# An LSTM over 256 steps with a residual: one TensorE loop over 64 groups of four steps

**Profiler page.** One profiled execution on the slowest core, in us unless ns is written; L12 is line 12 of the kernel. 1 busy time (PEld: TensorE's weight loads), 2 busy tenths in 40 slices (PEclk: granted clock), 3 DMA queues, 4 the chain that ended last, 5 costly groups with the idle time before them and its releaser, 6 DMA issues.

```text
span 546.2 us, 72152 instructions
## 1 busy us (share of the span) xinstructions
PE 476.9 (87%) x33419; PEld 416.6 (76%) x33419; DVE 312.9 (57%) x2239; ACT 255.2 (47%) x1600; POOL 0.7 (0%) x6
## 2 busy tenths in 40 slices
PE   8688888988888888888898888888988898889886
PEld 7577777777777777777777777777777777777775
DVE  1455556556565565656556565565556555655655
ACT  0145444444544454444544454455454544444443
POOL 0000000000000000000000000000000000000000
PEclk8779999999999999999999999999999999999999
DMA  8311111111111111111111111111111111111110
GB/s 257 105 35 34 41 39 44 44 35 39 43 44 43 29 53 34 43 40 43 44 33 53 31 44 44 41 43 34 46 41 39 43 35 48 34 43 43 38 43 22
DMA packets 44673, 25.76 MB, mean 47 GB/s; under 512 B 4972, under 2 KB 44124, under 8 KB 44636
## 3 DMA queue, kind: packets, MB, share of 16 engines
q1 hardware_dynamic: 44204, 23.85, 15.5%
q10 hardware_dynamic: 432, 1.57, 0.8%
HBM read 23.31 MB, written 2.10 MB: 47 GB/s over the span
## 4 chain that ended last, share of the span: by engine, by line
PE 56%; DVE 25%; issue 10%; ACT 7%; DMA 1%; SPq 0%; DVEq 0%
PE gates_ps L340 46%; DVE gates_ps L246 9%; DVE products L253 8%; PE proj_ps L371 7%; ACT gates L214 6%; DVE h L266 5%; DVE gates L246 2%; DMA b_in<-in_L_cond_b_dram 1%; PE turn_ps L328 1%; PE turn_ps L333 1%; DVE xproj L231 0%; ACT tanh_c L220 0%; PE gates_ps L403 0%; ACT tanh_o L217 0%; PE gates_ps L377 0%
## 5 line engine op out<-in xcount | busy, mean ns | idle before, releaser
L340 PEld LDWEIGHTS gates_ps<-h,wh 128*32 128x32 f32 x32768 | 320.9, 109 | 93.6 <-issue 79.5
L340 PE MATMUL gates_ps<-h,wh 128*32 128x32 f32 x32768 | 342.9, 199 | 50.7 <-DVE h L266 40.5
L253 DVE SCALAR_TENSOR_TENSOR products<-gates 128x16 f32<-128x16 f32 x512 | 89.2, 174 | 199.6 <-ACT gates L214 199.3
L214 ACT ACTIVATE gates<-gates_ps 128x24 f32<-128x24 f32 x512 | 97.6, 191 | 208.4 <-PE gates_ps L340 184.7
L371 PE MATMUL proj_ps<-xT,wx_piece 128*128 128x128 f32 x512 | 125.6, 328 | 10.4 <-issue 10.3
L220 ACT ACTIVATE tanh_c<-gates_ps 128x8 f32<-128x8 f32 x512 | 88.9, 175 | 23.2
L371 PEld LDWEIGHTS proj_ps<-xT,wx_piece 128*128 128x128 f32 x512 | 76.9, 189 | 26.4 <-issue 17.2
L246 DVE SCALAR_TENSOR_TENSOR gates_ps<-products 128x8 f32<-128x8 f32 x512 | 89.4, 175 | 8.8
L266 DVE SCALAR_TENSOR_TENSOR h<-tanh_o,tanh_c 128x8 f32<-128x8 f32 x512 | 85.4, 167 | 8.8 <-ACT tanh_c L220 0.7
L246 DVE SCALAR_TENSOR_TENSOR gates<-products 128x8 f32<-128x8 f32 x512 | 81.2, 159 | 0.0
L217 ACT ACTIVATE tanh_o<-gates_ps 128x16 f32<-128x16 f32 x256 | 46.9, 183 | 28.2 <-PE gates_ps L340 3.5
(11 more groups left out here) (41 smaller groups left out, 27.3 us busy)
## 6 DMA issues: line engine op xcount, KB each, us to landing
wx_piece<-in_L_cond_Wx_dram SPq DMA_DIRECT2D x256, 64.0 KB, 1.9
y<-in_x_dram SPq DMA_DIRECT2D x15, 128.0 KB
out_dram<-y SPq DMA_DIRECT2D x15, 128.0 KB
x_rows<-in_x_dram SPq DMA_DIRECT2D x14, 128.0 KB
wx<-in_L_cond_Wx_dram ACTq DMA_DIRECT2D x2, 512.0 KB, 4.6
wh<-in_L_cond_Wh_dram ACTq DMA_DIRECT2D x1, 512.0 KB, 6.7
wh<-in_L_cond_Wh_dram SPq DMA_DIRECT2D x1, 512.0 KB, 6.9
x_rows<-in_x_dram SPq DMA_DIRECT2D x3, 112.0 KB
```

Source lines behind the costliest of these rows:

```text
L214: nc.scalar.activation(gates[:, t % 2, c, 0:3 * N].rearrange("p (g n) -> p g n", n=N), preact(t, c, 3), ACT.Tanh, scale=0.25).then_inc(tan ...
L253: nc.vector.scalar_tensor_tensor(out=products[:, c, :], in0=g[:, 0:2 * N], scalar=1.0, in1=g[:, 2 * N:4 * N], op0=ALU.add, op1=ALU.mult).t ...
L340: last = nc.tensor.matmul(gates_ps[U * j:U * (j + 1), s % 2, part, W * third:W * (third + 1)], wh[:, c, col:col + U], h[:, c, :, :].rearra ...
```

**Starting point.**

| what | value |
|---|---|
| median time, three runs | 546.12 us |
| the profiled execution's own time | 548.15 us |
| its span | 546.2 us |
| TensorE matmul busy | 476.9 us (87%), 33,419 records |
| VectorE busy | 312.9 us (57%), 2,239 instructions |
| ScalarE busy | 255.2 us (47%), 1,600 instructions |
| recurrent matmuls, L340 | 32,768 records, 342.9 us busy |
| projection matmuls, L371 | 512 records, 125.6 us busy |
| chain that ended last | TensorE 56%, VectorE 25%, issue 10%, ScalarE 7% |
| granted TensorE clock over the span | 0.983 of full speed |

**Computes.**

```python
xW = einsum('ntd,dk->ntk', x, Wx) + b          # Wx (256, 1024)
def step((h, c), xw_t):
    a = xw_t + h @ Wh                          # Wh (256, 1024), h (8, 256)
    i, f, o = sigmoid(a[:, :H]), sigmoid(a[:, H:2*H]), sigmoid(a[:, 2*H:3*H])
    g = tanh(a[:, 3*H:])
    c = f * c + i * g
    h = o * tanh(c)
h, c start as cond_1024 and 0; the result is x + the h of all 256 steps
```

**Patch.** TensorE's loop becomes one loop of 64 groups of four steps, and x is transposed, projected and h is transposed in groups of 32 rows. In front of a step's matmuls stands the wait for h alone; the wait for the next seed stands behind them. Behind the first step of a group TensorE turns 32 rows of h and of x (the x with a matrix that has 2 on its diagonal), behind the other three it makes 24, 24 and 16 projection matmuls of 128x32 weights from a resident Wx. The bias is added for all eight pieces by one instruction per group. VectorE writes c once, to SBUF, where ScalarE's tanh reads it; before, it wrote it to PSUM and, by a second addition, to SBUF. The first half's gates are finished two matmuls (four records) earlier in the order of a step. x for the sum and the output move through a ring of four tiles of 32 rows. Ahead of the loop eight steps are projected, and the g columns of Wx are doubled once. After the loop the last four values of h take the same way as all others.

```diff
-    BLOCK = P // N
-    NBLK = T // BLOCK
 
     BODY = 4
-    TURNS = BLOCK // BODY
+    NW = T // BODY
     W = BODY * N
 
-    LEAD = 2
-    FIRST = BLOCK + LEAD
+    TICK = 16 // BODY
+
+    RING = 4
...
+    PIECES = [(I, 0), (F, 0), (G, 0), (I, 1), (F, 1), (G, 1), (O, 0), (O, 1)]
+    THIRD = {I: 0, F: 1, G: 2}
...
+        def turned_x():
+            return turn_ps[:, 0:NC * W]
+
+        def turned_h():
+            return turn_ps[0:NC * W, 2 * P:3 * P]
...
-            def load_window(w):
-                w = min(w, NBLK - 1)
-                t0 = BLOCK * w + LEAD
-                t1 = min(t0 + BLOCK, T)
-                sp.dma_start(x_rows[0:(t1 - t0) * N, :], x_steps[t0:t1]).then_inc(x_rows_loaded, 16)
-
-            def load_piece(i):
-                m, c = divmod(i % (NM * NC), NC)
-                sp.dma_start(wx_piece[i % BODY][:, :], Wx[P * c:P * (c + 1), P * m:P * (m + 1)]
-                             ).then_inc(piece_loaded[i % BODY], 16)
-
+            def load_rows(w):
+                w = min(w, NW - 1)
+                sp.dma_start(x_rows[:, :], x_steps[BODY * w:BODY * (w + 1)]).then_inc(x_rows_loaded, 16)
+
+            def load_y(w):
+                r, turn = w % RING, w // RING
+                if turn:
+                    sp.wait_ge(y_stored[r], 16 * NC * turn)
+                for c in range(NC):
+                    sp.dma_start(y[W * c:W * (c + 1), r, :], window_rows(x_steps, w, c)).then_inc(y_loaded[r], 16)
+
+            def store(w):
+                sp.wait_ge(y_ready, w + 1)
+                for c in range(NC):
+                    sp.dma_start(window_rows(out_steps, w, c), y[W * c:W * (c + 1), w % RING, :]
+                                 ).then_inc(y_stored[w % RING], 16)
+
...
+            load_rows(2)
+            load_y(0)
+            for i in range(NW):
+                sp.wait_ge(x_turned, i + 1)
+                if i + 1 < NW:
+                    load_rows(i + 3)
+                if i > 1:
+                    store(i - 2)
+                if i + 1 < NW:
+                    load_y(i + 1)
+            store(NW - 2)
+            store(NW - 1)
...
                 at = N * ((t - 1) % BODY)
                 nc.scalar.copy(gates_ps[:, t % 2, :, 0:3 * W].rearrange("p r (g w) -> p r g w", w=W)[:, :, :, at:at + N],
-                               projected(t).rearrange("p (r g n) -> p r g n", r=3, g=3)).then_inc(gates_seeded, 1)
-
-            def keep_h(group):
-                for c in range(NC):
-                    act.wait_ge(h_ready[c], BODY * (group + 1) + 1)
-                if group % TURNS == TURNS - 1:
-                    act.wait_ge(h_turned, group // TURNS + 1)
-                at = BODY * ((group + 1) % TURNS)
-                nc.scalar.copy(hist[:, :, at:at + BODY, :].rearrange("p c t n -> p c (t n)"),
-                               h[:, :, :, :].rearrange("p c t n -> p c (t n)")).then_inc(hist_ready, 1)
-
+                               xproj[t // BODY % 2][:, t % BODY, :].rearrange("p (r g n) -> p r g n", r=3, g=3)
+                               ).then_inc(gates_seeded, TICK)
+
+            def keep_h(w):
+                for c in range(NC):
+                    act.wait_ge(h_ready[c], TICK * (BODY * (w + 1) + 1))
+                act.wait_ge(h_turned, w + 1)
+                nc.scalar.copy(hist[:, :, :].rearrange("p c r -> p (c r)"),
+                               h[:, :, :, :].rearrange("p c t n -> p (c t n)")).then_inc(hist_ready, 16)
+
...
                     act.wait_ge(c_ready[c], t + 1)
-                    nc.scalar.activation(tanh_c[:, c, :], c_ps(t, c), ACT.Tanh, scale=0.5).then_inc(tanh_c_done[c], 1)
+                    nc.scalar.activation(tanh_c[:, c, :], gates[:, (t + 1) % 2, c, 3 * N:4 * N], ACT.Tanh, scale=0.5
+                                         ).then_inc(tanh_c_done[c], 1)
+            keep_h(NW - 1)
...
+            def copy_proj(w, ps, width, at):
+                nc.vector.tensor_tensor(xproj[w % 2][:, :, 0:NM * N].rearrange("p t (m n) -> p m t n", n=N),
+                                        ps[:, 0:NM * width].rearrange("p (m w) -> p m w", w=width)[:, :, at:at + W]
+                                        .rearrange("p m (t n) -> p m t n", n=N),
+                                        bias[:, :].unsqueeze(2).unsqueeze(3).to_broadcast([P, NM, BODY, N]), ALU.add
+                                        ).then_inc(xproj_ready, 1)
+
+            def add_x(w):
+                dve.wait_ge(h_turned, w + 2)
+                dve.wait_ge(y_loaded[w % RING], 16 * NC * (w // RING + 1))
+                nc.vector.scalar_tensor_tensor(out=y[:, w % RING, :], in0=turned_h(), scalar=0.5, in1=y[:, w % RING, :],
+                                               op0=ALU.mult, op1=ALU.add).then_inc(y_ready, 1)
 
...
                 def new_c(c):
                     dve.wait_ge(products_done[c], t + 1)
-                    add_up(c, c_ps(t, c)).then_inc(c_ready[c], 1)
-
-                def keep_c(c):
-                    add_up(c, gates[:, (t + 1) % 2, c, 3 * N:4 * N]).then_inc(c_kept, 1)
+                    nc.vector.scalar_tensor_tensor(out=gates[:, (t + 1) % 2, c, 3 * N:4 * N], in0=products[:, c, N:2 * N],
+                                                   scalar=0.5, in1=products[:, c, 0:N], op0=ALU.mult, op1=ALU.add
+                                                   ).then_inc(c_ready[c], 1)
 
                 def hidden(c):
                     dve.wait_ge(tanh_c_done[c], t + 1)
                     nc.vector.scalar_tensor_tensor(out=h[:, c, t % BODY, :], in0=tanh_o[:, c, :], scalar=1.0,
                                                    in1=tanh_c[:, c, :], op0=ALU.add, op1=ALU.mult
-                                                   ).then_inc(h_ready[c], 1)
+                                                   ).then_inc(h_ready[c], TICK)
 
                 multiply(0)
                 new_c(0)
                 multiply(1)
-                keep_c(0)
                 new_c(1)
                 hidden(0)
-                keep_c(1)
                 hidden(1)
...
+            for i in range(NW):
+                for s in range(BODY):
+                    step(BODY * i + s)
+                    if s == 0:
+                        dve.wait_ge(x_turned, i + 1)
+                        nc.vector.tensor_copy(xT[:, :, :].rearrange("p c r -> p (c r)"), turned_x()).then_inc(xT_ready, 16)
+                    if s == 2 and i:
+                        add_x(i - 1)
+                    if s == 3:
+                        dve.wait_ge(proj_done, i + 2)
+                        copy_proj(i + 2, proj_ps, W, 0)
+            add_x(NW - 1)
 
+            def turn_h():
+                for c in range(NC):
+                    last = nc.tensor.matmul(turned_h()[W * c:W * (c + 1), :], hist[:, c, :], ident[:, :],
+                                            start=True, stop=True, skip_group_check=True)
+                last.then_inc(h_turned, 1)
+
             def turn_x():
                 for c in range(NC):
-                    last = nc.tensor.transpose(turn_ps[:, P * c:P * (c + 1)], x_rows[:, P * c:P * (c + 1)], ident[:, :])
+                    for j in range(NJ):
+                        last = nc.tensor.matmul(turned_x()[U * j:U * (j + 1), W * c:W * (c + 1)],
+                                                x_rows[:, P * c + U * j:P * c + U * (j + 1)], twice[0:W, 0:W],
+                                                start=True, stop=True, skip_group_check=True)
                 last.then_inc(x_turned, 1)
 
-            def turn_h():
-                for c in range(NC):
-                    last = nc.tensor.transpose(turn_ps[:, H_AT + P * c:H_AT + P * (c + 1)],
-                                               hist[:, c, :, :].rearrange("p t n -> p (t n)"), ident[:, :])
-                last.then_inc(h_turned, 1)
-
-            def recur(s, c, part, q, to, third):
-                for j in range(NJ):
+            def recur(s, c, part, q, to, third, j0=0, j1=NJ):
+                for j in range(j0, j1):
                     col = HID * q + P * to + U * j
                     last = nc.tensor.matmul(gates_ps[U * j:U * (j + 1), s % 2, part, W * third:W * (third + 1)],
                                             wh[:, c, col:col + U], h[:, c, :, :].rearrange("p t n -> p (t n)"),
                                             start=False, stop=(c == NC - 1), skip_group_check=True)
                 return last
 
-            def step(k, turn, s):
-                t = BLOCK * k + BODY * turn + s
-                pe.wait_ge(gates_seeded, t + 1)
-                pe.wait_ge(h_ready[0], t + 1)
+            def project(m, moving, width):
+                q, to = PIECES[m]
+                for c in range(NC):
+                    for j in range(NJ):
+                        col = HID * q + P * to + U * j
+                        last = nc.tensor.matmul(proj_ps[U * j:U * (j + 1), width * m:width * (m + 1)], wx[:, c, col:col + U],
```

(234 more changed lines are left out.)

38 lines of the change are left out of this document (5 added, 33 removed).

**Effect.** Slower: a run takes 8.8% more time than it did.

The changed kernel takes 595.12 us (median of four runs, 594.27 to 595.51), the kernel before 546.5 us beside it: a ratio of 1.0884, 95% interval 1.0861 to 1.0907. It is slower by 48.6 us, far outside the predicted range.

The account below looks back on a forecast made before the run. The prediction took the chain through one time step, TensorE first, as the bound. Its sum was 546.1 - 6.8 - 3 + 5 + 2.5 - 3 = about 541 us, range 531 to 549.

Parts of the forecast that it names:

- The strongest way to the other side: Turns and waits behind each group's first step overrun by 0.25 us instead of 0.08, 16 us in all: 552 us.
- Block edges: Between blocks of 16 steps: fifteen edges, each costing 0.45 us extra, go away, saving about 6.8 us.
- the start: Before the loop: two bias copies instead of sixteen and half the projection columns give back about 3 us.
- The tanh of c from SBUF: In each step's chain: reading SBUF adds about 15 ns, of which some 10 show, 2.5 us over 256 steps.
- the single wait: Before each step's matmuls: saves a hundredth or two of the 0.14 us after h, about 3 us in all.
- the changed order of the matmuls: Within a step: finishing the first half two matmuls earlier only feeds the shorter tail; no term in the sum.

**Why the prediction was wrong.**

**The main cause.** The changed kernel has SyncE issue five small transfers per group of four steps (32 rows of x, two halves of x for the sum, two halves of the output), 320 in all, and in the loop all of them behind the turn of x, so that they fall across the second and third step of a group. Each holds up TensorE's stream of small matmuls: these two steps take 2.23 and 2.58 us, and 2.02 each when GpSimd issues the same transfers. With GpSimd's issues the kernel's span is 551.0 us instead of 593.1, that is 42.1 of the 46.9 us by which the span grew. In the loop alone it is more. From the first step's start to the last one's the changed kernel takes 571.4 us, and with GpSimd's issues 526.3, so SyncE's issues cost 45.1 us; GpSimd's run gives 3 us of it back behind the last step, which lies 9.5 instead of 6.5 us ahead of the end. The first and the last step of the changed kernel, then of the one with GpSimd's issues:

```profile
15.24 1.34 PE L317 MATMUL gates_ps<-h,wh 128*32 128x32 f32 x128 [2.52 <-ACT gates_ps L183]
586.60 1.35 PE L317 MATMUL gates_ps<-h,wh 128*32 128x32 f32 x128 [0.22 <-DVE h L244]
15.28 1.34 PE L318 MATMUL gates_ps<-h,wh 128*32 128x32 f32 x128 [2.52 <-ACT gates_ps L184]
541.54 1.35 PE L318 MATMUL gates_ps<-h,wh 128*32 128x32 f32 x128 [0.22 <-DVE h L245]
```

With four of the five left out the time is 560.0 us; with five such loads added to the old kernel, whose TensorE program stays as it was, the time rises from 547.5 to 600.6 us.

**The step that failed.** The prediction added up matmuls, waits and instructions of VectorE and ScalarE, and did not count the transfers at all; so they stood in its sum at nothing, without a reason. The old kernel already showed a price: its rare transfers of x rows and of output, which go by the same row order, lie beside steps whose 128 records mostly take 1.36 to 1.42 instead of 1.31 us. Its timeline has one such pair:

```profile
297.32 1.40 PE L340 MATMUL gates_ps<-h,wh 128*32 128x32 f32 x128 [0.20 <-DVE h L266]
297.52 0.59 SPq L166 DMA_DIRECT2D out_dram<-y  x1
```

There were two of these per 16 steps; now there are twenty. At the 0.09 us of this pair, 320 issues come to an estimated 29 us, more than the 5 us that the prediction hoped to gain. (One step in 16, the thirteenth of a block, takes 1.37 us without such a transfer beside it.)

Without this loss the change would still have gained nothing: with GpSimd's issues the kernel took 552.8 us, the old one beside it 547.5. A second term, the step's own length, is below.

**The strongest way to the other side, as the prediction named it,** was that the turns of h and x and their waits behind the first step of a group overrun, for which its sum had 5 us. They do not: that step takes 2.02 us like the fourth. The 5 us were not needed, and the loss lay in the two steps behind.

**Block edges and the start: right.** The 0.45 us at each of the fifteen block edges are gone, 6.8 us, and the first step begins at 15.24 instead of 18.44 us, 3.2 us against 3 forecast. The second figure is from one execution each and partly luck: in the other runs of the changed kernel the first step begins at 12.87 to 15.28 us.

**The tanh of c from SBUF and the single wait: right in kind, wrong in size, and two things were missed.** The prediction had 2.5 us more for a slower tanh and 3 us less for the single wait. In the old kernel tanh of c takes 175 ns from PSUM; in the new one it takes 203 ns from SBUF, 28 more where 15 were estimated. In front of a step far more is saved than the hundredth or two forecast: from the end of h to the first matmul it was 0.14 us, and is 0.05. (The loop's counting became simpler with the single wait; which of the two saves it was not tried.) The old kernel's timeline around one h:

```profile
280.48 0.44 ACT L220 ACTIVATE tanh_c<-gates_ps 128x8 f32<-128x8 f32 x2
280.54 0.17 DVE L246 SCALAR_TENSOR_TENSOR gates_ps<-products 128x8 f32<-128x8 f32 x1
280.69 0.17 DVE L266 SCALAR_TENSOR_TENSOR h<-tanh_o,tanh_c 128x8 f32<-128x8 f32 x1
```

and the chain of the new one, piece by piece (start us, us):

```profile
305.76 0.17 DVE gates L238
305.93 0.01 issue
305.94 0.02 DVEq L243
305.96 0.04 issue
306.00 0.18 DVE h L244
```

The matmuls follow at 306.22 us. But ahead of h stands a piece "DVEq", the wait for tanh of c as an instruction of its own, and then 0.04 us more. In the old kernel no such piece stands there: h starts at 280.69 us, before the second c ends (280.71). The one difference in the instruction is that h's semaphore now counts by four instead of by one. That this causes the separate wait is read from the two traces, and was not run by itself. From the start of tanh of c to that of h it was 0.21 us (280.48 to 280.69) and is 0.30 (305.70 to 306.00). The chain goes through the second c, which ends at 305.93, and not through tanh, which ends at 305.90; so most of the 0.09 us is the separate wait, and the slower tanh hardly shows. So the gain in front of the matmuls was spent ahead of h.

An undisturbed step takes 2.02 instead of 1.97 us all the same, some 12 us over 256 steps. This is TensorE's own part: the 128 records of a step take 1.35 instead of 1.31 us, also with GpSimd's issues, and tanh of o follows them at the same distance as before (0.06 and 0.07 us). The prediction had the changed order of the matmuls down at nothing. Whether this order or the place of the second wait among the matmuls makes the 0.04 us was not tried.

**The sum with the measured sizes:** 546.2 - 6.8 - 3.2 + 12 + 45.1 = 593.3 us, against a span of 593.1.

**What did not explain it.** With 8 instead of 32 moving columns in the projections the kernel took 591.8 us, with half as many projection matmuls 588.8 us, and with the loop begun two steps later the same two steps stayed slow (604.3 us). So neither the projections' array time, nor their number, nor the place in the loop is the cause.

The Trainium skill's page "SBUF — State Buffer", section "SBUF: two separate sides", says that engine ports and DMA ports cannot contend with each other. The run with GpSimd's issues agrees with it: the same bytes moved and the step stayed at 2.02 us. The Trainium skill's page "DMA: Bandwidth & Descriptors", sections "Issuing engine by pattern" and "Terms", says that descriptors of transfers from SyncE are made by hardware and those from GpSimd by software. No run here shows what in SyncE's issue reaches TensorE, the issue itself or the making of its descriptors.

**What to carry to other kernels.**

Where a chain of small matmuls has no slack, count the transfers that another engine issues beside it, not only their bytes, and look whether the matmul rows beside an issue are longer than the others: 1.40 against 1.31 us was in the first trace. Cutting a transfer into smaller groups multiplies the issues; if they must be many, try them from another engine (here GpSimd) or in a stretch where TensorE waits (not tried here), and measure. When the waits or the counting of a semaphore change, look at both engines: here 0.09 us were saved in front of the matmuls and 0.09 us appeared ahead of h, with a wait that had become an instruction of its own.

**What the runs showed of the hardware that was not expected.**

- An issue of a row-ordered transfer by SyncE thins TensorE's records, 0.2 to 0.4 us behind the issue's end, at a full granted clock and with hardly any DMA traffic in the stretch. In the changed kernel's trace, from 60 to 540 us, 164 issues have recurrent records running all the while from 0.15 to 0.45 us behind their end; behind 163 of them two neighbouring records begin more than 40 ns apart. The price is some 0.14 us (45.1 us for the 313 issues of the loop) to 0.17 us (53.1 us over 320 added). Issued by GpSimd, the same transfers left TensorE's dense steps at 2.02 us, with such a gap behind 2 of 108 issues.
- Not every transfer does it: the old kernel's 64 KB loads of pieces of Wx, one per step and issued by SyncE in 0.33 us, leave no such gap behind any of 221 issues in the same stretch, and the steps that run then have records of 1.31 us. What in a transfer makes the difference, its row order or its shape, stays open; it was not tried.
- A tanh of 8 columns took 175 ns from PSUM and 203 ns from SBUF.
